# Conv attention blocks on one core: wide unread products ahead of TensorE's work, and GpSimd's softmax normalising in one two-tensor pass

## The diff under test

- `gather_eps` and `added_eps` go. `gather` starts and ends its own sum, and VectorE adds the epsilon to the variance with a new instruction (`add_eps`, one for each of the five sets), on which `set_rstd` now waits.
- TensorE opens with 11 unread products, then `a_product`, the first two gathers, and 6 more unread products. The order behind it is new throughout: batches are taken in the order 0, 1, 2, then 4, 5, 3, then 6, 7 or close to it.
- `normal_probs` is one two-tensor multiplication of 512 columns on GpSimd for batches 2 to 7, the reciprocal being read with a stride of zero; VectorE now does batches 0 and 1.
- `x1_plus_bias` becomes a two-tensor addition too, its column read with a stride of zero, and stands earlier in GpSimd's queue for most batches.
- The orders of all queues and the tables of PSUM banks are written anew. GpSimd's `a_low` now stands ahead of the first `set_rstd`; the stores leave in the order 0, 4, 5, 1, 3, 2, 6, 7. One column is added to the loaded vectors, and nothing reads it.

```diff
-            def make_eps():
-                pool.memset(neg_half[:, :], -0.5)
-                pool.memset(added_eps[:, :, :, :, :], 0.0).then_inc(pool_set, 1)
...
+            def make_half():
+                pool.memset(neg_half[:, :], -0.5).then_inc(half_ready, 1)
...
             def normal_probs(b):
-                for j in range(J):
-                    p = pool.tensor_scalar(probs[:, b, j, :], probs[:, b, j, :], s_inv[:, b, j:j + 1], None, ALU.mult)
-                p.then_inc(pn_pool, 1)
+                pool.tensor_tensor(probs[:, b, :, :], probs[:, b, :, :], s_inv[:, b, :].unsqueeze(2).to_broadcast([P, J, L]),
+                                   ALU.mult).then_inc(pn_pool, 1)
...
             def x1_plus_bias(b):
-                pool.tensor_scalar(y_all[:, b, :], x1T[:, b, :], y_bias[:, :], None, ALU.add).then_inc(x1b_ready, 1)
+                pool.tensor_tensor(y_all[:, b, :], x1T[:, b, :], y_bias[:, :].to_broadcast([P, L]), ALU.add).then_inc(x1b_ready, 1)
...
+            def add_eps(n):
+                a, z = STAT_SETS[n]
+                dve.tensor_scalar(mv[:, a:z, 1], mv[:, a:z, 1], EPS, None, ALU.add).then_inc(veps_ready, 1)
...
-            def gather_eps(n):
-                a, z = STAT_SETS[n]
-                pe.matmul(banks[GATHER_PS[n]][:, 0:(z - a) * GC * 6], same_group[:, :],
-                          added_eps[:, 0:z - a, :, :, :].rearrange("p b s j k -> p (b s j k)"), start=True, stop=False)
-
             def gather(n):
                 a, z = STAT_SETS[n]
                 pe.matmul(banks[GATHER_PS[n]][:, 0:(z - a) * GC * 6], same_group[:, :],
-                          spread[:, a:z, :, :].rearrange("p b s k -> p (b s k)"), start=False, stop=True).then_inc(gather_done, 1)
+                          spread[:, a:z, :, :].rearrange("p b s k -> p (b s k)"), start=True, stop=True).then_inc(gather_done, 1)
...
             pe.wait_ge(rest_set, 1)
-            turn_over(9)
-            pe.wait_ge(eps_ready, 1)
-            gather_eps(1)
-            gather_eps(2)
-            gather_eps(0)
+            turn_over(11)
+            pe.wait_ge(qk_in, 16)
+            a_product()
+            pe.wait_ge(groups_ready, 1)
             pe.wait_ge(spread_ready, 1)
             gather(0)
             pe.wait_ge(spread_ready, 2)
             gather(1)
-            pe.wait_ge(qk_in, 16)
-            a_product()
-            gather_eps(4)
-            pe.wait_ge(spread_ready, 3)
-            gather(2)
+            turn_over(6)
             pe.wait_ge(vo_in, 16)
             wvo_product()
...
```

More of the change, by code:

```diff
@@ L766, in _ @@
             a_bias_copy()
-            dve.wait_ge(scales_ready, 2)
-            h_norm(1)
+            dve.wait_ge(x_in[7], 16)
+            channel_stats(7)
             dve.wait_ge(stats_ready, 6)
@@ L772, in _ @@
             channel_stats(6)
+            dve.wait_ge(rstd_ready, 2)
+            set_scales(1)
+            dve.wait_ge(gather_done, 3)
+            group_stats(2)
+            dve.wait_ge(stats_ready, 8)
+            spread_stats(4)
+            dve.wait_ge(scales_ready, 2)
+            h_norm(1)
+            dve.wait_ge(gather_done, 4)
+            group_stats(3)
+            dve.wait_ge(mv_ready, 3)
+            add_eps(2)
+            v_bias_sum()
+            dve.wait_ge(mv_ready, 4)
+            add_eps(3)
@@ L773, in _ @@
+            dve.wait_ge(s_done, 1)
+            s_max(0)
+            dve.wait_ge(gather_done, 5)
+            group_stats(4)
             dve.wait_ge(rstd_ready, 3)
             set_scales(2)
-            dve.wait_ge(x_in[7], 16)
-            channel_stats(7)
+            dve.wait_ge(mv_ready, 5)
+            add_eps(4)
             dve.wait_ge(scales_ready, 3)
+            h_norm(2)
             h_norm(3)
-            dve.wait_ge(stats_ready, 8)
-            spread_stats(4)
-            h_norm(2)
@@ L782, in _ @@
-            dve.wait_ge(gather_done, 4)
-            group_stats(3)
-            v_bias_sum()
-            dve.wait_ge(s_done, 1)
-            s_max(0)
+            dve.wait_ge(rstd_ready, 4)
+            set_scales(3)
+            dve.wait_ge(probs_ready, 1)
+            s_recip(0)
+            dve.wait_ge(y_bias_done, 1)
+            y_bias_scaled()
+            dve.wait_ge(scales_ready, 4)
+            h_norm(5)
+            h_norm(4)
+            dve.wait_ge(s_inv_ready, 1)
+            normal_probs(0)
@@ L1110, in _ @@
             u_plain(0)
+            pe.wait_ge(spread_ready, 3)
+            gather(2)
             pe.wait_ge(wvo_ready, 1)
@@ L1119, in _ @@
             s_product(0)
+            pe.wait_ge(h_ready, 2)
+            u_plain(1)
+            gather(4)
+            val_product(1)
+            pe.wait_ge(one_in, 16)
+            y_bias_product()
             pe.wait_ge(u_ready, 2)
             s_product(1)
-            pe.wait_ge(spread_ready, 5)
-            gather(4)
+            pe.wait_ge(h_ready, 3)
+            val_product(2)
+            pe.wait_ge(h_ready, 4)
+            val_product(3)
+            pe.wait_ge(h_ready, 5)
+            val_product(5)
@@ new lines, in _ @@
+            pe.wait_ge(val_ready, 5)
+            pe.wait_ge(h_lo_ready, 4)
+            u_product(5)
+            pe.wait_ge(u_lo_ready, 1)
+            s_product(2)
+            val_product(7)
+            pe.wait_ge(pn_dve, 2)
+            p_transposes(1)
+            pe.wait_ge(pT_ready, 1)
+            att_product(0)
+            pe.wait_ge(u_lo_ready, 2)
+            s_product(4)
+            pe.wait_ge(val_ready, 7)
+            pe.wait_ge(u_lo_ready, 3)
+            s_product(5)
+            pe.wait_ge(u_lo_ready, 4)
```

1054 lines of the change are left out of this document (509 added, 545 removed).

## What the kernel has to compute

```python
# block 0
h = group_norm(x, scale, bias)             # 32 groups of 4 channels, over all positions, eps 1e-5
q, k, v = h @ wq + bq, h @ wk + bk, h @ wv + bv
attn = softmax(q @ k.T * C ** -0.5)        # 256 x 256 per batch
x = (attn @ v) @ wo + bo + x
# block 1, 8 heads of 16 channels
q, k, v = split(x @ w_qkv + b_qkv)
q = softmax(q, over the 16 channels); k = softmax(k, over the positions)
context = k.T @ v                          # 16 x 16 per head
out = (context applied to q) @ w_out + b_out
x = x + out * sigmoid(gamma) + beta
```

## The kernel as it stood

| what | value |
| --- | --- |
| median of 3 runs | 70.1 us (69.97 to 70.32) |
| profiled execution, its own time | 70.25 us |
| its span, first to last instruction | 68.4 us |
| busy in the span: TensorE products | 59.1 us |
| GpSimd | 49.0 us |
| VectorE | 41.9 us |
| ScalarE | 41.6 us |

### Profiler output for the unedited kernel

How to read it: one execution, slowest core, us unless ns; L and a number is a source line. 1 busy time by engine, 2 the same in 40 slices (tenths; PEclk the granted TensorE clock), 3 DMA queues, 4 the chain that set the end, 5 groups by cost and what they waited for, 6 DMA issues and landing times.

```text
span 68.4 us, 1147 instructions
## 1 busy us (share of the span) xinstructions
PE 59.1 (86%) x373; PEld 54.1 (79%) x373; DVE 41.9 (61%) x135; ACT 41.6 (61%) x133; POOL 49.0 (72%) x78
## 2 busy tenths in 40 slices
PE   2999999999968998897599999999999519899930
PEld 2898989879958787895599979999999317899810
DVE  2166957227998865489084868463878064984570
ACT  0722207417994998986299988778484093756600
POOL 4872910592899599999959899725999999873000
PEclk9999999999999999999999999999999995599999
DMA  0889500000000000000000000000000202002244
GB/s 0 227 193 327 214 0 0 0 0 0 0 10 5 0 5 0 0 0 5 0 0 0 0 10 0 0 0 0 0 0 0 77 0 77 0 10 77 77 156 150
DMA packets 2886, 2.77 MB, mean 40 GB/s; under 512 B 448, under 2 KB 2752, under 8 KB 2880
## 3 DMA queue, kind: packets, MB, share of 16 engines
q1 hardware_dynamic: 2448, 2.43, 11.5%
q10 hardware_dynamic: 432, 0.27, 1.3%
HBM read 1.64 MB, written 1.05 MB: 39 GB/s over the span
## 4 chain that ended last, share of the span: by engine, by line
PE 44%; POOL 33%; DVE 8%; DMA 6%; ACT 2%; issue 1%; SPq 1%
POOL probs L257 14%; POOL y_all L265 11%; PE bank L1054 6%; DMA xT_all<-in_x 6%; PE bank L1039 4%; PE bank L1048 4%; PE bank L1079 3%; PE bank L1033 3%; PE bank L1074 3%; PE bank L1084 3%; PE bank L1087 3%; POOL q L268 3%; PE bank L1029 3%; POOL hT_lo L252 2%; POOL x1T_lo L261 2%; DVE y_all L727 2%
## 5 line engine op out<-in xcount | busy, mean ns | idle before, releaser
L257 POOL TENSOR_SCALAR probs<-probs,s_inv 128x256 f32<-128x256 f32 x14 | 13.0, 945 | 1.9 <-DVE s_inv L694 1.8
L415 ACT ACTIVATE probs<-bank,neg_smax 128x256 f32<-128x256 f32 x16 | 7.5, 479 | 2.0 <-DVE neg_smax L691 2.0
L1054 PE MATMUL bank<-probsT,vals 128*128 128x256 f32 x32 | 8.1, 379 | 0.0
L1079 PE MATMUL bank<-k_exp,v 128*128 128x128 f32 x32 | 5.8, 320 | 2.3 <-ACT v L430 2.3
L691 DVE TENSOR_REDUCE neg_smax<-bank 128x2 f32<-128x512 f32 x8 | 5.5, 688 | 3.0 <-PE bank L1039 1.9
L265 POOL TENSOR_SCALAR y_all<-x1T,y_bias 128x256 f32<-128x256 f32 x8 | 7.3, 924 | 0.1
L1079 PEld LDWEIGHTS bank<-k_exp,v 128*128 128x128 f32 x32 | 5.3, 232 | 2.6 <-ACT v L430 2.5
L261 POOL TENSOR_TENSOR x1T_lo<-x1T,x1T_hi 128x256 fp32r<-128x256 f32 x8 | 5.8, 731 | 1.7 <-ACT x1T_hi L423 1.7
L1048 PE MATMUL bank<-ident,probs 128*128 128x128 f32 x32 | 5.0, 280 | 2.1 <-POOL probs L257 2.0
L420 ACT ACTIVATE probsT<-bank 128x512 f32<-128x512 f32 x8 | 4.8, 602 | 3.0 <-PE bank L1048 2.9
L433 ACT ACTIVATE q<-q 128x256 f32<-128x256 f32 x8 | 3.3, 428 | 4.9 <-POOL q L268 4.9
(11 more groups left out here) (116 smaller groups left out, 188.0 us busy)
## 6 DMA issues: line engine op xcount, KB each, us to landing
xT_all<-in_x SPq DMA_DIRECT2D x8, 128.0 KB, 3.9
out_y<-y_all SPq DMA_DIRECT2D x8, 128.0 KB, 1.7
one_s<-in_w_one SPq DMA_DIRECT2D x1, 320.0 KB, 4.1
qk_s<-in_w_qk ACTq DMA_DIRECT2D x1, 128.0 KB, 2.8
vo_s<-in_w_vo ACTq DMA_DIRECT2D x1, 128.0 KB, 4.1
vec<-in_vectors ACTq DMA_DIRECT2D x1, 5.0 KB, 3.0
```

The source lines that it names most:

```text
L257: p = pool.tensor_scalar(probs[:, b, j, :], probs[:, b, j, :], s_inv[:, b, j:j + 1], None, ALU.mult)
L415: e = act.activation(probs[:, b, j, :], full(S_PS[b])[:, j, :], ACT.Exp, bias=neg_smax[:, b, j:j + 1], accum_out=s_sum[:, b, j:j + 1])
L1054: m = pe.matmul(wide(ATT_PS[b]), vals[:, b, k, :], probsT[:, b, k, :], start=(k == 0), stop=(k == J - 1))
L1079: m = pe.matmul(square(CTX_PS[b]), v1[:, b, j, :], k_exp[:, b, j * C:(j + 1) * C], start=(j == 0), stop=(j == J - 1))
```

## Timing with the edit

Faster: a run takes 11.3% less time than it did.

The changed kernel takes 62.22 us (median of 4 runs, 62.03 to 62.3) against 70.21 for the one before beside it: a ratio of 0.8868, 95% interval 0.8831 to 0.8906. The 70.21 takes in one execution at 71.95, in a slower state that the ratio leaves out; without it the median is the 70.1 of the table. The forecast was 60.7 with a range of 59.0 to 66.5.

What follows compares the result with a forecast made beforehand. TensorE and GpSimd were taken to share the bound, TensorE alone after the change. Start 14.7, work 38.7, loss 2.0 and end 3.5 gave a 58.9 us span; 1.85 more made 60.7 us, range 59.0 to 66.5.

Steps and rivals of the forecast that it cites:

- The mechanism of the body: Body: shorter GpSimd passes, 8.4 us less work, end TensorE's waits on GpSimd; TensorE, with 38.7 us left, bounds to the end.
- The signs given for that: Body: probs passes on GpSimd at 1.15 us, no TensorE wait over 1 us from 15 on, late 5s gone.
- The signs given for the clock: Opening: u_plain(0) pieces near 7.7 us at 0.22 each, first s_max before 12, last h_norm near 16.
- Rival 2: GpSimd's probs: the two-tensor pass at 512 columns saves nothing, 1.9 us as before; 63.7 us, chance 0.10.
- I put it up from about the second run of unread products: Opening: TensorE's clock rises to 2.4 GHz about there, because 17 unread products stand where nine did; bounds 4 and 15.4 us.
- rival 1: Opening: the unread products do not lift the clock, VectorE waits, the body starts 2.9 us later; 63.6 us, chance 0.23.
- start of the body: End of the opening: TensorE starts u_product(2) at 14.7 us, with the clock up and VectorE's queue setting the pace.
- TensorE's work, as forecast: Body: 6 u, 6 s, 2 value products and 3.92 us for each of eight batches, 38.7 us at the higher clock.
- loss and end: Body and tail: TensorE loses 2.0 us, against the old 6.8; 3.5 us from last product to end of span, unchanged.
- the parts that were taken to cancel: Start to h_norm(0): seeds gone, unread products, add_eps and a_low added, gather and group_stats freed; 7.25 us instead of 7.32.

Runs made afterwards that it cites:

- 16, 10 and 2: Changed kernel with 16 unread products at the start, none behind the gathers, 10 ahead of u_plain(0), 2 ahead of u_plain(1): 59.89 us.
- 16, 4, 7 and 2: Changed kernel with one-tensor h_norm and unread products: 16 at start, 4 after second gather, 7 ahead of u_plain(0), 2 ahead of second u_plain: 59.24 us.
- 13, 10 and 2: Changed kernel with 13 unread products at the start, none behind the gathers, 10 ahead of u_plain(0), 2 ahead of u_plain(1): 59.37 us, one execution 61.53.
- 13 with the short h_norm: Same as 13, 10 and 2, with VectorE's h_norm as one operation on one tensor with two scalar columns: median 60.49 us.

## Looking back

### Why the prediction was right and wrong

**The mechanism of the body was right.** GpSimd named the old waits, its two short forms took it off the chain, and TensorE became the bound to the end. The signs given for that are there: the probs pass at 1.04, y_all at 0.61, no wait of TensorE above 0.33 us after 15, no late 5s. The signs given for the clock are not, in the profile of 62.03: the first s_max is at 13.21, not before 12. Rival 2 fell with the 1.04 us. By the Trainium skill (GPSIMD Engine Reference, Engine selection) one-input operations run on GpSimd at roughly line rate and two-input ones about half as fast as VectorE's. For these forms that order is turned round: the two-input ones took 0.55 and 0.66 of the price of the one-input ones. The runs set against each other put 4.8 us on the two forms in the new order (61.84 against 66.59) and some 5.5 in the old one (64.64 against 70.2). The rest of the change (the order, the seeds, one more pass on VectorE, here without any unread product) has 2.8 with the short forms and some 3.6 with the old ones.

**The step that failed is the clock:** "I put it up from about the second run of unread products". The sentence after it, that no row shows it to be enough, was the right one to have built the chances on: of the ten executions of the changed kernel three lie near 59.0 and seven near 62.2, and of the four with the old forms behind the same opening three lie near 64.0 and one at 67.0. A profile of the late course and two of the early one show the clock; the others go by their times. Where it failed the course was rival 1's: u_plain(0) at the doubled price, VectorE waiting for TensorE (1.25 us at s_max(0) against the 2.2 worked out, but 2.1 at the gathers against 0.7), the body 3.1 us later (2.9 worked out). Rival 1 had a chance of 0.23; in these executions it came in eight of fourteen. Why the same opening goes either way stays open.

**Two terms were mis-sized, the other way.** By the order of the sum, for the profile of 62.03 us:

| term | forecast | early rise (59.0) | late rise (62.03) |
| --- | --- | --- | --- |
| start of the body | 14.7 | 14.9 | 18.0 |
| TensorE's work, as forecast | 38.7 | 38.7 | 38.7 |
| loss and end | 2.0 + 3.5 | 3.6 | 3.6 |
| span | 58.9 | 57.2 | 60.3 |

The 38.7 is the forecast's own in all three columns; what it missed counts as loss. TensorE's last product ends at 57.49 in the late-rise trace, so 39.5 us after 18.02: the losses in the body are 0.8, not 2.0, and TensorE stands idle for 0.2 of it. The end is 60.3 - 57.5 = 2.8. The 3.5 was counted from the first of the last three y_sum, when two y products had still to end; from there to the last product's end, some 0.8 us, it had been booked as end, and the tail itself did not change. So the forecast of 60.7 came out between the two groups with two errors against each other: the start was 3.3 too early, loss and end 1.9 too large. That it lies only 1.5 from the measured 62.22 is luck. In the case it was made for, the time is 59.0, and the sum was 1.7 too high.

**The head apart from the clock.** h_norm(0) came at 6.59, not 7.25: the parts that were taken to cancel gained 0.7 on the 7.32 before, and which of them did was not tried apart. The low parts of hT had no term of their own on the way to the body; they cost 1.02 us on the mean, against 0.79 before, and the last h_norm pair ends at 19.86 instead of near 16 (at 16.74 with the early rise). The first split product waits for GpSimd's low part in the traces of both courses, 0.33 and 0.44 us. That VectorE and GpSimd share their way to SBUF, and get in each other's way when VectorE reads two tensors there, is what the Trainium skill says (GPSIMD Engine Reference, Key points). The 1.59 us of the low part beside VectorE's two-tensor probs pass agree; no run here moved the two apart.

### What to carry to other kernels

Where two engines share the bound, price the short form of the one that the waits name from its nearest rows, and count the other's whole work from the point where the wait ends: where the clock rose as assumed, that sum held within 2 us here. Whether a change lifts the clock is open as long as no row shows that opening lifting it: forecast both courses, and run several executions before one trace is believed. Here the versions with unread products also in the stops that follow (16, 10 and 2, or 16, 4, 7 and 2) rose early in every execution, by their times, and with 13, 10 and 2 one of six did not; which of these places does it was not tried apart. Check what the unread products push back.

### What the runs showed of the hardware that was not expected

- The same opening, alike within 0.1 us up to 5 us, has TensorE at 2.4 GHz from about 5.5 us in one execution and from about 14 in another; 3.1 us of the result hang on it, and what decides it is not shown.
- A level once gained was lost again in the head after TensorE stood still for 1.66 us (19 unread products in one run) and for 1.55 us (13 with the short h_norm). It was kept across 0.35 and 0.44 us (the changed kernel's early course).
- GpSimd takes 0.92 to 0.95 us for 256 columns of one tensor with a column as scalar, 0.61 for the same columns as two tensors with the column read at a stride of zero, and 1.04 for 512 columns in that form.
- GpSimd's 256-column pass over two tensors takes 1.59 us beside VectorE's 512-column pass over two tensors and 0.72 at its shortest; VectorE's two-column operation behind that pass takes 0.69 instead of 0.15. They stand side by side in the traces; moving them apart was not tried.
